# ALiBi window attention: 32-query blocks with 64 keys in place of 64-query blocks with 80 keys

**Profiler page.** The page is one execution under the profiler, slowest core; times in us unless marked ns, Lnnn a source line. Parts: engine busy times, 40 slices in busy tenths (PEclk is TensorE's granted clock), DMA queues, the critical chain, the costliest instruction groups (busy, mean ns, idle before and its releaser), DMA issues.

```text
span 1316.1 us, 30612 instructions
## 1 busy us (share of the span) xinstructions
PE 1138.3 (86%) x11572; PEld 696.8 (53%) x11572; DVE 852.5 (65%) x2306; ACT 887.8 (67%) x2386; POOL 659.1 (50%) x678
## 2 busy tenths in 40 slices
PE   7884069579999999999879999996899888899988
PEld 5431069535555555555424666663566643566643
DVE  3558833367777777777463888884667735676744
ACT  3773013147887887878768788874898863888963
POOL 1012057447777777776240222223988811988820
PEclk8997559789999999999999899998999999999989
DMA  9002118410000000000030222210111100111100
GB/s 330 25 0 64 61 58 279 142 41 1 1 1 1 1 2 1 1 1 1 1 142 1 62 63 63 72 43 33 24 30 30 31 8 0 23 30 29 24 15 33
DMA packets 30336, 58.29 MB, mean 44 GB/s; under 512 B 5443, under 2 KB 17227, under 8 KB 29550
## 3 DMA queue, kind: packets, MB, share of 16 engines
q1 hardware_dynamic: 28142, 54.58, 13.3%
q0 software_dynamic: 2048, 1.74, 0.6%
HBM read 43.26 MB, written 6.55 MB: 38 GB/s over the span
## 4 chain that ended last, share of the span: by engine, by line
PE 62%; ACT 16%; DVE 11%; issue 6%; POOL 3%; DMA 2%; SPq 0%; ACTq 0%; DVEq 0%; POOLq 0%
ACT win_soft_local L1686 7%; PE bank L1234 5%; PE bank L1221 4%; PE pair L1180 4%; PE bank L1654 4%; PE bank L1635 4%; PE bank L1191 4%; PE bank L1674 3%; PE pair L1645 3%; PE bank L2454 2%; PE bank L1666 2%; PE pair L1183 2%; ACT win_sq_local L2235 2%; PE bank L2153 2%; PE pair L1191 2%
## 5 line engine op out<-in xcount | busy, mean ns | idle before, releaser
L1462 POOL TENSOR_TENSOR rope_part<-rope_part,rope_tab 128x512 f32<-128x512 f32 x64 | 81.7, 1276 | 91.1 <-DVE rope_part L1376 91.1
L2373 POOL TENSOR_TENSOR win_part<-win_part,scaled_tab 128x512 f32<-128x512 f32 x64 | 92.0, 1438 | 47.8 <-DVE win_part L2311 47.7
L1686 ACT ACTIVATE win_soft_local<-bank,win_neg_max_local,rq 128x128 f32<-128x128 f32 x256 | 114.2, 474 | 0.0
L1720 POOL TENSOR_TENSOR win_soft_alibi<-win_soft_alibi,win_inv_alibi 128x320 f32<-128x320 f32 x64 | 46.0, 721 | 135.2 <-DVE win_inv_alibi L1709 135.2
L1221 PEld LDWEIGHTS bank<-ident,soft 128*128 128x128 f32 x640 | 69.7, 141 | 80.0 <-ACT softT L1319 44.1
L1303 ACT ACTIVATE soft<-bank,neg_max 128x256 f32<-128x256 f32 (+3 forms) x224 | 111.0, 511 | 0.9 <-DVE neg_max L1382 0.9
L1221 PE MATMUL bank<-ident,soft 128*128 128x128 f32 x640 | 102.1, 282 | 7.5 <-ACT softT L1319 3.7
L278 POOL TENSOR_SCALAR h<-ln_norm,mod 128x512 f32<-128x512 f32 x28 | 24.3, 870 | 153.7 <-DVE ln_norm L262 153.7
L1474 POOL TENSOR_SCALAR soft<-soft,exp_inv 128x128 f32<-128x128 f32 (+1 forms) x128 | 95.8, 767 | 10.9 <-DVE exp_inv L1406 10.9
L1382 DVE CUSTOM_DVE_ANT_0 bank<-bank,att_mask 128x128 f32<-128x128 f32 (+3 forms) x224 | 98.3, 498 | 0.0
L1319 ACT ACTIVATE softT<-bank 128x512 f32<-128x512 f32 x128 | 77.7, 607 | 8.9 <-PE bank L1221 6.7
(11 more groups left out here) (408 smaller groups left out, 3249.7 us busy)
## 6 DMA issues: line engine op xcount, KB each, us to landing
moe_w<-in_moe_w SPq DMA_DIRECT2D x8, 960.0 KB, 6.1
y_tok<-in_moe_w SPq DMA_DIRECT2D x8, 960.0 KB, 6.6
sloped<-in_alibi_bias SPq DMA_DIRECT2D x22, 320.0 KB, 3.0
v_even<-v_odd SPq DMA_DIRECT2D x32, 128.0 KB, 2.2
moe_w<-in_alibi_bias SPq DMA_DIRECT2D x10, 320.0 KB, 2.9
v_even<-v_odd SPq DMA_DIRECT2D x32, 96.0 KB, 2.2
y_dram<-zeros SPq DMA_DIRECT2D x8, 256.0 KB
htok_dram<-htok SPq DMA_DIRECT2D x2, 1024.0 KB
```

What stands on the lines that cost most here:

```text
L1462: nc.gpsimd.tensor_tensor(rope_part[2 * piece + 1][:, :], rope_part[2 * piece + 1][:, :], rope_tab[:, 2 * piece + 1, :], ALU.mult).then_in ...
L1686: nc.scalar.activation(a["soft"][u % 2][:, j, :], tile, ACT.Exp, bias=low, scale=rq[:, u % 2, j:j + 1], accum_out=a["sum"][:, u % 2, j:j + ...
L1720: nc.gpsimd.tensor_tensor(a["soft"][u % 2][:, js, :], a["soft"][u % 2][:, js, :], a["inv"][:, u % 2, js].unsqueeze(2).to_broadcast([128, 4 ...
L2373: nc.gpsimd.tensor_tensor(swapped, swapped, scaled_tab[:, 2 * j + 1, :], ALU.mult) \
```

**Starting point.**

| | before |
|---|---|
| time, median of 3 | 1319.96 us (1317.05 to 1320.26) |
| the profiled execution's own time | 1317.96 us |
| its span in the profile | 1316.1 us |
| TensorE matmul busy | 1138.3 us (86%) |
| VectorE busy | 852.5 us (65%) |
| ScalarE busy | 887.8 us (67%) |
| GpSimd busy | 659.1 us (50%) |
| first and last division of the ALiBi stage (start) | 727.8 and 893.0 us |
| TensorE's share of the chain that ended last | 62% |

**Computes.**

```python
q = _rmsnorm((x @ wq.T).reshape(B, L, 16, 64), q_norm_w)
k = _rmsnorm((x @ wk.T).reshape(B, L, 4, 64), k_norm_w)   # broadcast to 16 heads
v = (x @ wv.T).reshape(B, L, 4, 64)
rel = pos[None, :] - pos[:, None]
bias = slopes[:, None, None] * rel[None]
masked = (rel > 0) | (rel < -16)
bias = where(masked, -inf, bias)
attn = softmax(einsum('bqhd,bkhd->bhqk', q, k) / sqrt(64) + bias)
out = einsum('bhqk,bkhd->bqhd', attn, v).reshape(B, L, 1024) @ wo.T
```

**Patch.** The query blocks become 32 wide, with a reach of 64 keys (32 before the block, 32 in it). A tile still has 128 partitions: two heads times two 32-query blocks, now by 64 keys, so two tiles stand side by side in 128 columns and one transpose turns both. Scores: 32 matmuls with 32 columns of weights and 64 moving columns, where there were 16 with 64 and 80. Transposes: four in one group and one copy out of PSUM, where there were two groups of four and two copies. Values: 32 matmuls over 64 keys with 32 moving columns, each in a quadrant of the array, to two banks by the parity of the tile, where there were 16 over 80 keys with 64 moving columns in one bank. The sums of squares of the queries go to bank 4 and are split into two halves of 8 matmuls, at two places of the slot. The stored values, the bias table and the copy of the result follow this layout; at the end of the stage the first steps of the next layer norm have other banks and places.

```diff
-SHORT = 80
+REACH = 64
@@ kv_value
-            for i in range(2):
-                blk = 2 * (f % 4) + i
-                last = pe.matmul(bank[(7, 1)[f % 2]][0:SHORT, 256 * i:256 * i + 256],
-                                 hh(f // 4, 64 * blk + 64 - SHORT, SHORT), kv_w[:, 1, :], start=True, stop=True)
+            for sub in range(2):
+                for i in range(2):
+                    blk = 2 * (f % 4) + i
+                    last = pe.matmul(bank[(7, 1)[f % 2]][64 * i:64 * i + 64, 256 * sub:256 * sub + 256],
+                                     hh(f // 4, 64 * blk + 32 * sub - 32, REACH), kv_w[:, 1, :], start=True, stop=True)
@@ alibi_pe
-            def query_sums(u):
-                pe.wait_ge(sem("win_sq"), W.at("win_sq", u, 1))
...
-                win_query_sums(pe, a["sq"][:, u % 2, :])
+            def query_sums(u, half):
...
+                for k in range(4):
+                    for hd in range(2):
+                        lo, to, j = 64 * hd, 64 * side(hd, half), 4 * half + k
+                        last = pe.matmul(bank[4][to:to + 64, j:j + 1], a["sq"][lo:lo + 64, u % 2, 64 * j:64 * j + 64],
+                                         head_sum[lo:lo + 64, lo:lo + 1], start=True, stop=True)
+                last.then_inc(sem("win_ssq"), 1)
 
             def scores(u):
...
-                win_scores(pe, W, a, u, key_parts(u))
...
+                for k in range(4):
+                    for sub in range(2):
+                        for half in range(2):
+                            for hd in range(2):
+                                lo, to, q = 64 * hd, 64 * side(hd, half) + 32 * sub, 256 * half + 64 * k + 32 * sub
+                                last = pe.matmul(bank[2 + half][to:to + 32, REACH * k:REACH * k + REACH],
+                                                 a["q"][u % 2][lo:lo + 64, q:q + 32],
+                                                 kv_k[p % 2][lo:lo + 64, b, PAD + q - 32:PAD + q + 32],
+                                                 start=True, stop=True)
+                last.then_inc(sem("win_s"), 1)
+
+            def transpose(u):
+                pe.wait_ge(sem("win_normed"), W.at("win_normed", u, 2))
...
+                for n in range(4):
+                    last = pe.transpose(bank[7][:, 128 * n:128 * n + 128],
+                                        a["soft"][u % 2][:, 2 * n:2 * n + 2, :].rearrange("p j k -> p (j k)"), ident[:, :])
+                last.then_inc(sem("win_pt"), 1)
 
             def values(u):
-                win_values(pe, W, a, u, lambda u, j: kv_v[u // PAIRS][0:SHORT, j, 128 * (u % 2):128 * (u % 2) + 128])
...
+                for n in range(4):
+                    for sub in range(2):
+                        for i in range(2):
+                            for hd in range(2):
+                                lo, row = 64 * hd, 64 * i
+                                v_at = 128 * (u % 2) + lo
+                                at = 128 * n + 64 * side(hd, n // 2) + 32 * sub
+                                last = pe.matmul(pair[lo:lo + 64, i, 64 * n + 32 * sub:64 * n + 32 * sub + 32],
+                                                 kv_v[u // PAIRS][row:row + 64, 2 * n + sub, v_at:v_at + 64],
+                                                 a["softT"][row:row + 64, at:at + 32], start=True, stop=True)
+                last.then_inc(sem("pv_raw"), 1)
@@ slots of TensorE
-                on(W, query_sums, s + 2)
-                on(W, transpose, s, 0)
+                on(W, query_sums, s + 2, 0)
+                on(W, transpose, s)
                 on(W, project, s + 3)
-                on(W, transpose, s, 1)
...
+                on(W, query_sums, s + 2, 1)
                 on(W, values, s)
@@ ScalarE
-            def transposed(u, half):
-                win_transposed(act, W, a, u, half)
+            def transposed(u):
...
+                nc.scalar.activation(a["softT"][:, 0:T], bank[7][:, :], ACT.Copy).then_inc(sem("win_pt_read"), 1)
...
-                on(W, transposed, s, 0)
+                on(W, transposed, s)
                 on(W, exps, s + 1, 0)
-                on(W, transposed, s, 1)
@@ VectorE
             def heads(u):
-                win_heads(dve, W, a, u)
...
+                nc.vector.tensor_copy(a["out"][u % 2][:, :].rearrange("p (n i q) -> p i n q", n=4, i=2),
+                                      pair[:, :, 0:256].rearrange("p i (n q) -> p i n q", n=4)) \
+                  .then_inc(sem("win_pv_read"), 1)
```

More of the change, by code:

```diff
@@ L188, in ln_bank, with ln_variance_bank @@
                 return bank[(1, 2, 4, 1)[n - 16]][:, :]
+            if 28 <= n < 32:
+                return bank[(4, 2)[n % 2]][:, :]
             return bank[5 * (n % 2)][:, :] if n >= 28 else bank[n % 3][:, :]
+        def ln_variance_bank(n):
+            return bank[3 if n < 28 else 5 if n < 32 else 1][:, :]
         def ln_centred(pe, k, b):
@@ L207, in ln_variance @@
                 pe.wait_ge(sem("ln_log"), n)
-            pe.matmul(bank[1 if n >= 28 else 3][:, :], mean[:, :], ln_square[:, n % 2, :], start=True, stop=True) \
+            pe.matmul(ln_variance_bank(n), mean[:, :], ln_square[:, n % 2, :], start=True, stop=True) \
               .then_inc(sem("ln_variance"), 1)
@@ L238, in ln_root @@
                 act.wait_ge(sem("filled"), 1)
-            nc.scalar.activation(ln_log[:, n % 2, :], bank[1 if n >= 28 else 3][:, :], ACT.Ln,
+            nc.scalar.activation(ln_log[:, n % 2, :], ln_variance_bank(n), ACT.Ln,
                                  bias=eps_col[:, 0:1]).then_inc(sem("ln_log"), 1)
@@ L1589, in adaln_blocks @@
                    "pv_raw": 1, "win_pv_read": 1, "win_out": 1, "pair_added": 0}
-        PLAIN = dict(ROTATED, win_proj=1, win_sq=1, win_turned=0, win_ssq=1, win_log=1, win_rs=1, win_rq=0, win_sum=0,
-                     win_q=1, win_k=0, win_v_read=0, win_v_raw=0, win_summed=2)
+        PLAIN = dict(ROTATED, win_proj=1, win_sq=1, win_turned=0, win_log=1, win_rs=1, win_rq=0, win_sum=0,
+                     win_q=1, win_k=0, win_v_read=0, win_v_raw=0, win_summed=2, win_ssq=2, win_pt=1, win_pt_read=1)
         def win_alloc(tag, keys):
@@ L1731, in adaln_blocks @@
         q_w8 = tmp_sb("q_w8", [128, 1])
-        A6 = win_alloc("alibi", SHORT)
-        log_qa = tmp_sb("log_qa", [128, 2, NBLK // 2])
+        A6 = win_alloc("alibi", REACH)
+        log_qa = tmp_sb("log_qa", [128, NBLK])
         rq_a = tmp_sb("rq_a", [128, 2, NBLK])
@@ L1739, in adaln_blocks @@
         alibi_wo = moe_w[1][:, 0:1024].rearrange("p (j n) -> p j n", n=128)
-        sloped = [tmp_sb(f"sloped{i}", [128, NBLK, SHORT]) for i in range(2)]
-        sloped.append(moe_w[1][:, 1024:1024 + NBLK * SHORT].rearrange("p (j n) -> p j n", n=SHORT))
+        sloped = [tmp_sb(f"sloped{i}", [128, NBLK, REACH]) for i in range(2)]
+        sloped.append(moe_w[1][:, 1024:1024 + NBLK * REACH].rearrange("p (j n) -> p j n", n=REACH))
         def kv_key(pe, j):
@@ L1786, in kv_take @@
             act.wait_ge(sem("kv_v_raw"), f + 1)
-            nc.scalar.activation(kv_v[f // 4][0:SHORT, 2 * (f % 4):2 * (f % 4) + 2, :],
-                                 bank[(7, 1)[f % 2]][0:SHORT, :].rearrange("p (i c) -> p i c", i=2), ACT.Copy) \
+            nc.scalar.activation(kv_v[f // 4][:, 2 * (f % 4):2 * (f % 4) + 2, :],
+                                 bank[(7, 1)[f % 2]][:, :].rearrange("p (i c) -> p i c", i=2), ACT.Copy) \
               .then_inc(sem("kv_v_read"), 1)
@@ L1889, in alibi_pe @@
             W, a = W6, A6
-            def key_parts(u):
-                b, p = divmod(u, PAIRS)
-                return lambda j: [(0, lambda lo: kv_k[p % 2][lo:lo + 64, b, 64 * j + 128 - SHORT:64 * j + 128])]
             def project(u):
@@ L1899, in project @@
                   .then_inc(sem("win_proj"), 1)
-            def query_sums(u):
-                pe.wait_ge(sem("win_sq"), W.at("win_sq", u, 1))
-                if u:
-                    pe.wait_ge(sem("win_log"), W.at("win_log", u))
-                else:
-                    pe.wait_ge(sem("kv_v_read"), 4 * B)
-                win_query_sums(pe, a["sq"][:, u % 2, :])
+            def query_sums(u, half):
+                if half == 0:
+                    pe.wait_ge(sem("win_sq"), W.at("win_sq", u, 1))
+                    if u:
+                        pe.wait_ge(sem("win_log"), W.at("win_log", u))
+                else:
+                    pe.wait_ge(sem("win_ssq"), W.at("win_ssq", u, 1))
+                for k in range(4):
[4 more added lines that the diff above has]
+                last.then_inc(sem("win_ssq"), 1)
             def scores(u):
+                b, p = divmod(u, PAIRS)
                 if u == 0:
@@ L1912, in scores @@
                 pe.wait_ge(sem("win_q"), W.at("win_q", u, 1))
-                win_scores(pe, W, a, u, key_parts(u))
-            def transpose(u, half):
-                win_transpose(pe, W, a, u, half)
-            def values(u):
```

(78 more changed lines are left out.)

**Forecast.** The prediction took TensorE's work in the 32 units of the ALiBi stage, about 5.13 us each, as the bound. It summed 1320 - 2.2 (units) - 1.5 (stage ends) to about 1316 us, range 1302 to 1331.

**After the run.** Run time went up by 2.7%.

| | before | after |
|---|---|---|
| median | 1318.51 us (4 runs) | 1354.21 us (4 runs, 1346.59 to 1360.49) |
| ratio of after to before | | 1.027, 95% interval 1.0205 to 1.0335 |
| the profiled execution's own time | 1317.96 us | 1358.37 us |
| its span | 1316.1 us | 1356.6 us |
| first to last division of the ALiBi stage | 727.8 to 893.0, 165.2 us | 729.9 to 930.0, 200.1 us |

The kernel is slower by 2.7%. Of the 40.5 us between the spans, 34.9 lie between the first and the last division of the stage, 2.1 ahead of them, and 1.7 between the last division and the first one of the next stage (42.4 us, where it was 40.7). The profiled execution took 1358.37 us at a mean granted clock of 0.930; the other three took 1360.49, 1350.06 and 1346.59 us at 0.931, 0.938 and 0.936, so the clock's part in the traced loss is larger than in two of them.

A forecast was written before the change was run, and what follows sets the result against it.

The forecast's parts named there:

- The named way to a slower kernel: ALiBi stage: scores and values at 22 ns a matmul take 1.41 us each, unit +0.51 us, about 1336 us; slower: 0.27.
- Scores +0.42 us, at 17.5 ns an instruction: ALiBi unit on TensorE: scores go from 32 to 64 instructions, from 0.70 us to 1.12 us.
- The rival in the prediction, that narrower weights load faster: ALiBi scores: 32 weight columns load faster than 64, scores near 0.6 us, unit gains 0.5 us more, about 1302 us.
- Splitting the query sums +0.05 us: ALiBi unit on TensorE: query sums issued in two parts cost a second start, 0.05 us per unit.
- Transposes -0.58 us, values +0.04 us: ALiBi unit on TensorE: second group of four transposes goes, saving 0.58 us; values, now 64 instructions, go from 1.08 to 1.12 us.
- -0.07: ALiBi unit on TensorE: transposes, scores, values and query sums together change by -0.07 us, times 32 is -2.2 us.
- The ends of the stage give 1.5 us: Ends of the ALiBi stage, where TensorE is not full: one round of transpose and copy fewer saves perhaps 1.5 us.

**Why the prediction was wrong.**

The prediction was 1316 us, range 1302 to 1331; the kernel took 1354.21 us, slower by 2.7%. The named way to a slower kernel, small matmuls at 22 ns each and 1336 us, did not come true either: they took 12 ns.

**The main cause: TensorE ran out of instructions.** The prediction added up a unit of TensorE's work from the price of each small matmul, 17 ns, and took for granted that the added instructions, 340 a unit where there were 221, arrive in time; its sum has no term for their supply. This is the step that failed. In the changed kernel TensorE stops 13 times in the stage, for 0.6 to 2.0 us and 17 us in all, eight times inside groups of score matmuls. Each stop stands before an instruction at the same place in a block of 256, and TensorE goes on 1.3 to 1.5 us behind the end of a 16 KB instruction transfer; at none of the stage's 41 such places does it go on earlier behind a transfer than 1.29 us. TensorE's idle time in the stage grew by 15.9 us. With the new layout kept and only scores and values put back to half as many, wider matmuls (the second half of each block then meets the keys of the first), the kernel took 1300.8 us and the gaps were gone, against 1354.2 us; an undisturbed unit got 0.49 us shorter, 16 us in 32 units, and the gaps and the clock of the changed kernel account for at most 33 of the other 38 us (TensorE idle for 20.5 and then 7.4 us of the stage, 46.5 and then 6.8 us at 1.2 GHz). With finer scores alone in the kernel before, 64 instructions more a unit, gaps of up to 1.1 us appeared and it took 1331.4 us, where the 0.23 us a unit by which its scores grew make 1326.

**The second half of the loss: the clock.** The granted clock fell from 2.4 to 1.2 GHz in or right behind four of the 13 gaps. The stage spent 46.5 us at 1.2 GHz instead of 8.1, up to 19.2 us more; 30.7 of the added 38.4 us lie behind those four, and 6.8 at the start of the stage, whose cause is not shown. These are figures of one execution, of 1358.37 us with a mean clock of 0.930; those of 1346.59 and 1350.06 us had 0.936 and 0.938, so the clock's part differs from one to the next. The prediction treated the clock as given, since the stage ran at 1.00 before. With the output projection moved between values and scores, all work the same, the longest gap in the scores fell from 2.0 to 0.7 us, the time at half clock to 8.2 us in its traced execution and the median of the kernel to 1341.0 us. The Trainium skill, page "TensorE: Matmul & The Clock Gate", section "Part 1: The HAM clock gate (the "warmup" mystery)", has the throttled rate as the default that activity releases; the trace agrees in that each of the four low stretches begins in a gap or up to 1.6 us behind one. What decides behind which gap the clock falls stays open: it fell behind one of 1.16 us and stayed at 1.00 behind one of 1.98 us, and with the finer scores alone it stayed there behind all gaps, the longest of 1.09 us.

**"Scores +0.42 us, at 17.5 ns an instruction": too high.** 64 instructions with 32 columns of weights took 0.79 us, 12 ns each; the increase over 0.62 us from start to start is 0.17. The rival in the prediction, that narrower weights load faster, holds in direction: with the 80 moving columns kept, an instruction went from 19 to 13 ns as its weights went from 64 to 32 columns. Its saving came only in part: scores took 0.79 us and not 0.6.

**"Splitting the query sums +0.05 us": too low.** The prediction counted one more start. But the first half, 16 instructions in two quadrants and one bank, takes 0.56 us alone, as all 32 did before over four quadrants and two banks, and the second half with the values takes 1.52 us, where the values alone took 1.08: it adds 0.44. So the term was about +0.43. The halves alone, in the kernel before and still in two banks, cost 0.21 us a unit and 6 us in all; whether quadrants or banks set the price was not separated.

**"Transposes -0.58 us, values +0.04 us": right.** The second group is gone from the chain, and the values take 1.1 us in either kernel. The terms of the work together gave an undisturbed unit of 5.17 us against about 5.13, +0.04, where -0.07 was forecast. That the sum of work came so close is luck: two wrong terms, 0.25 too high and about 0.4 too low, partly cancelled, and it was not what decided.

**"The ends of the stage give 1.5 us": wrong in sign.** The first division came 2.1 us later, and the way from the last division to the next stage's first took 1.7 us more. Part of it is a wait of 2.46 us ahead of the first matmuls of the next layer norm's variance, at no border of blocks, where the kernel before waits 1.7 us; the run with half as many scores and values has the 2.46 us as well. The rest was not taken apart further.

**Rivals.** That the bias loads hold TensorE up is excluded: without 29 of 32 of them the kernel took 1352.3 us in its one run, with gaps before twelve of the same 13 instructions. That the gaps are waits on ScalarE or VectorE doesn't fit their place inside a group without waits, nor that ten small matmuls (40 instructions) more ahead of the stage move them to other matmuls, behind 58 and more of the 64 score instructions instead of 38 to 51, before the same numbers in the stream. What decides which borders have a gap is not shown: that a transfer begins late where the instructions ahead of the border are dense is only argued, and the place expected for the moved gap was off by one border. What the unsplit query sums would give in the new layout stays open.

**What to carry to other kernels.**

Splitting matmuls to fill the array's quadrants multiplies instructions, and TensorE can be starved of them: count TensorE's instructions (matmuls and weight loads, twice for f32) per microsecond in the densest run, not on average. Here 256 instructions of values and scores in about 1.9 us brought gaps of up to 2.0 us; 256 of values, finer scores and query sums in 2.5 us, in the old layout, brought gaps of up to 1.1 us; the kernel before, whose densest run is 192 instructions of the same three in 2.3 us, had none. The sign in a profile is "issue" time inside a group of like matmuls, at instruction numbers a multiple of 256 apart. Here two long matmuls between the dense groups shrank it, and half as many, wider matmuls removed it.

**What the runs showed of the hardware.**

- TensorE's instructions come in 16 KB transfers, one for 256 instructions (108 for 27753), each taking 0.9 to 1.5 us in the changed stage, and there a stalled TensorE restarts 1.3 to 1.5 us behind a transfer's end.
- A gap can cost more than itself: in the changed kernel, with gaps of 0.6 to 2.0 us, which sum to 17 us, the added 38.4 us at 1.2 GHz cost up to 19.2 us.
- An f32 matmul instruction with 64 rows and 32 columns of weights took 12 ns in a row of 64 with 64 moving columns and 13 ns with 80 (0.85 us for 64); with 64 columns of weights and 80 moving it took 19 ns (scores before, 0.62 us for 32).
- The same 32 one-column matmul instructions took 0.57 us in turns over four quadrants and two PSUM banks, and 0.78 us in turns over two quadrants in one bank and then the other two in the other.
